# Inverse root ahead of the last mask step, parts stored ahead of initial keys, masks by sequence, value stack cleared in pieces

## The diff under test

GpSimd computes the inverse root of block 0 ahead of the last mask step and waits for it; the root of block 1 stays behind that step. SyncE stores all parts of block 0's queries and keys ahead of the four stores of the initial keys, and waits for those only where it reads them back. The odd masks are filled and waited for by sequence: half of the first sequence's goes from VectorE to ScalarE, between its high part of the weights and of `x`; VectorE does the rest in four pieces. GpSimd clears the value stack in 8 memsets in place of one, and makes the parts of the maxima ahead of the low weights of the same step. The maxima of block 1 are transposed at step 31 in place of 30.

```diff
--- before.py
+++ after.py
@@ -117,7 +117,7 @@
 
 
     V_AT = {5: (0, 0), 6: (0, 1), 20: (1, 0), 21: (1, 1)}
-    ROWS_AT = {10: [("c", 0)], 17: [("m", 0)], 30: [("m", 1)]}
+    ROWS_AT = {10: [("c", 0)], 17: [("m", 0)], 31: [("m", 1)]}
     MAX_FROM = {9: 0, 22: 1}
     MAX_STEP = 2
     QB = 32
@@ -253,7 +253,7 @@
         s_identb = sem("identity_bf16_done")
         s_qfill = sem("query_stack_filled")
         s_rowq = sem("query_row_steps")
-        s_kmask = sem("odd_key_masks_stored")
+        s_kmask = [sem(f"odd_key_masks{s}_stored") for s in range(SEQ)]
         s_kmd = sem("even_key_masks_stored")
         s_kiz = sem("key_init_cleared")
         s_qkh = sem("qk_weights_high")
@@ -307,7 +307,7 @@
         s_dve = sem("dve_chain")
 
         NSTK = (3, 4)
-        KEY_FILLS = 2
+        KEY_FILLS = (3, 2)
         NPST = sum(len(rows) for rows in Q_ROWS + K_ROWS)
         HALF = HG * DH // 2
 
@@ -443,6 +443,8 @@
                     sp.wait_ge(sem, 16 * (NSTK[b] - 2))
                 sp.dma_start(KS[STACK, 1, :, s, :], keys[:, :, own]).then_inc(sem, 16)
                 if b == 0:
+
+                    sp.wait_ge(s_kid, 16 * len(sum(K_ROWS, ())))
                     sp.dma_start(KS[STACK, 0, :, s, 0:WIN], stacked(ki_dram)).then_inc(s_kis[s], 16)
                 sp.dma_start(KS[STACK, 0, :, s, WIN:L], keys[:, :, s * L:(s + 1) * L - WIN]).then_inc(sem, 16)
 
@@ -473,18 +475,16 @@
             fill_even_masks(0, H // 2)
             fill_even_masks(H // 2, H)
             load_weights(1)
-            store_parts(0, 0)
+            store_parts(0, 0, 1, 2)
 
             sp.wait_ge(s_ki, 4)
             for a in range(NPART):
                 store_rows(ki_dram, kip, a, K_ROWS[a], s_kid)
-            store_parts(0, 1, 2)
-
-            sp.wait_ge(s_kmask, KEY_FILLS)
+
             sp.wait_ge(s_qfill, 2)
             sp.wait_ge(s_pst[0], 16 * NPST)
-            sp.wait_ge(s_kid, 16 * len(sum(K_ROWS, ())))
             for s in range(SEQ):
+                sp.wait_ge(s_kmask[s], KEY_FILLS[s])
                 load_stacks(0, s)
             store_parts(1, *range(NPART))
 
@@ -623,14 +623,16 @@
             mask_step(odd, 2 * WIN - 1, -2, 1, 2)
             mask_step(top_rows, -1 - first_q, 1, -1, 3)
             mask_step(top_rows, WIN + first_q, -1, 1, 4)
+            pool.wait_ge(s_const, 1)
+            pool.wait_ge(s_mask, 5)
+            front_rstd(0)
+            pool.wait_ge(s_rstd, 1)
             pool.wait_ge(s_mask, 5)
 
             pool.affine_select(out=maskb[top_rows, :], in_=maskb[top_rows, :], compare_op=ALU.is_ge, fill=1.0,
                                base=M_ROW - ODD_END - 1, pattern=[[0, L]], channel_multiplier=-1).then_inc(s_mask, 1)
-            pool.wait_ge(s_const, 1)
             pool.wait_ge(s_rowq, 3)
             pool.wait_ge(s_mask, 6)
-            front_rstd(0)
             front_rstd(1)
 
             pool.wait_ge(s_qkh, 1)
@@ -639,8 +641,9 @@
             key_init_parts()
 
             def values_cleared():
-                pool.memset(V[:, :, :], 0.0).then_inc(s_vz, 1)
-                pool.wait_ge(s_vz, 1)
+                for u in range(SEQ * NQ):
+                    pool.memset(V[:, u, :], 0.0).then_inc(s_vz, 1)
+                pool.wait_ge(s_vz, SEQ * NQ)
                 for i in range(HG):
                     d0 = (i * DH + HALF) % (2 * HALF)
                     pool.memset(V[:, :, i * P:(i + 1) * P].rearrange("p u (g y) -> p u g y", y=HG * DH)[:, :, :, d0:d0 + DH],
@@ -649,6 +652,9 @@
             for n in range(UNITS):
                 if n == 0:
                     route_groups()
+                for use in beside[n]:
+                    if use[0] == "max" and use[2] == MAX_FILLS - 1:
+                        max_parts(use[1])
                 if n in HIGH_AT:
                     weights_low(HIGH_AT[n])
                 if n == 0:
@@ -656,9 +662,6 @@
                 if n == COMBINE_AT:
                     route_parts()
                     selection()
-                for use in beside[n]:
-                    if use[0] == "max" and use[2] == MAX_FILLS - 1:
-                        max_parts(use[1])
                 for w in weighted_at[n]:
                     low(w)
                 if n == PARTS_AT + 1:
@@ -1005,7 +1008,7 @@
             def values(b, s):
 
                 if b == 0:
-                    act.wait_ge(s_vz, 1)
+                    act.wait_ge(s_vz, SEQ * NQ)
                     act.wait_ge(s_viz, 1)
                     act.wait_ge(s_vinit, 16)
                     diag = (V[0:WIN, s * NQ, :].rearrange("p (i x) -> p i x", x=V_STEP)[:, :, 0:P]
@@ -1047,6 +1050,13 @@
                                      row_q[:, :].rearrange("p (a q) -> p a q", a=1)
                                      .broadcast_to([P, (h1 - h0) * NT * 2, WIN]), copy).then_inc(s_qfill, 1)
 
+            def fill_odd_masks(s, h0, h1):
+
+                act.wait_ge(s_mask, 6)
+                nc.scalar.activation(KS[:, 1, h0:h1, s, :],
+                                     maskb[:, :].rearrange("p (a r) -> p a r", a=1)
+                                     .broadcast_to([P, h1 - h0, L]), copy).then_inc(s_kmask[s], 1)
+
             def silu(n):
 
                 act.wait_ge(s_gr, n + 1)
@@ -1077,6 +1087,7 @@
             fill_queries(0, H // 2)
             act.wait_ge(s_wf, 16)
             nc.scalar.activation(qk_hi[:, :], WF[:, 0:2 * P], copy).then_inc(s_qkh, 1)
+            fill_odd_masks(0, 0, H // 2)
             front_high(0)
             weights_high(0)
             front_high(1)
@@ -1139,12 +1150,12 @@
                               row_qb[:, :].rearrange("p (a q) -> p a q", a=1)
                               .broadcast_to([P, (h1 - h0) * NT * 2, WIN])).then_inc(s_qfill, 1)
 
-            def fill_odd_masks(h0, h1):
+            def fill_odd_masks(s, h0, h1):
 
                 dve.wait_ge(s_mask, 6)
-                v.tensor_copy(KS[:, 1, h0:h1, :, :].rearrange("p h s r -> p (h s) r"),
+                v.tensor_copy(KS[:, 1, h0:h1, s, :],
                               maskb[:, :].rearrange("p (a r) -> p a r", a=1)
-                              .broadcast_to([P, (h1 - h0) * SEQ, L])).then_inc(s_kmask, 1)
+                              .broadcast_to([P, h1 - h0, L])).then_inc(s_kmask[s], 1)
 
             def front_part3(i):
 
@@ -1322,11 +1333,13 @@
             front_low(0)
             front_low(1)
             front_rest(0, 0)
+            fill_odd_masks(0, H // 2, 3 * H // 4)
             front_rest(0, 1)
+            fill_odd_masks(0, 3 * H // 4, H)
             front_part3(0)
             front_part3(1)
-            fill_odd_masks(0, H // 2)
-            fill_odd_masks(H // 2, H)
+            fill_odd_masks(1, 0, H // 2)
+            fill_odd_masks(1, H // 2, H)
             routing = (route_group_tops, route_groups_taken, route_group_mask, route_expert_tops,
                        route_experts_taken, route_sums, route_weights)
             for n in range(UNITS):
```

## The program it belongs to

```python
xn = layernorm(x)
# attention: 16 heads of 8, every query sees the 64 keys up to its own; 63 initial keys stand ahead
k_pad = concatenate([last_k_init, xn @ Wk.T]); v_pad = concatenate([last_v_init, xn @ Wv.T])
scores = einsum('blhd,blwhd->blwh', q, k_pad[:, idx]) * dh ** -0.5
attn = softmax(scores, axis=2) ; att = einsum('blwh,blwhd->blhd', attn, v_pad[:, idx]) @ Wo.T
# experts: sigmoid router, 4 of 8 groups, 8 of 32 experts, plus a shared one of twice the width
routed = einsum('tei,ehi->th', silu(h @ w_gate) * (h @ w_up) * combine, w_down)
shared = silu(h @ sh_gate.T) * (h @ sh_up.T) @ sh_down.T
out = x + att + routed + shared
```

## The kernel as it stood

| | before |
|---|---|
| time, median of 3 | 145.95 us |
| the profiled execution's own time | 146.96 us |
| its span on the slowest core (core 7) | 144.1 us |
| spans of the 8 cores | 140.7 to 144.1 us |
| TensorE busy | 130.1 us (90%) |
| VectorE, ScalarE, GpSimd busy | 95.7, 89.0, 86.5 us |
| share of TensorE in the chain that ended last | 65% |
| share of transfers in that chain | 10%, of which KS<-k_dram 7% |
| mean granted clock, dies 0 and 1 | 1.000, 0.988 |

### One profiled run, no edit

One profiled execution on the slowest core, in us unless ns is written; L12 is line 12 of the kernel. 1 busy time (PEld: TensorE's weight loads), 2 busy tenths in 40 slices (PEclk: granted clock), 3 DMA queues, 4 the chain that ended last, 5 costly groups with the idle time before them and its releaser, 6 DMA issues.

```text
span 144.1 us, 4328 instructions; the slowest of 8 cores (140.7 to 144.1 us)
## 1 busy us (share of the span) xinstructions
PE 130.1 (90%) x1744; PEld 97.4 (68%) x1744; DVE 95.7 (66%) x215; ACT 89.0 (62%) x167; POOL 86.5 (60%) x105
## 2 busy tenths in 40 slices
PE   5999959595979999998999999999998799899990
PEld 5998825482766767675777787777675575677770
DVE  4886989997549986456557374568886257437351
ACT  7668753499145635659858897614344447888840
POOL 7866799808953695595764630924838263566630
PEclk9999999999689999999999999999999999999998
DMA  4899992799999610120004390840100000000003
GB/s 144 184 229 187 247 344 75 185 197 185 225 280 247 189 74 0 17 106 0 5 9 114 86 212 19 245 58 13 51 0 0 5 9 0 5 5 5 0 0 146
DMA packets 20848, 14.76 MB, mean 102 GB/s; under 512 B 6751, under 2 KB 18910, under 8 KB 20830
## 3 DMA queue, kind: packets, MB, share of 16 engines
q1 hardware_dynamic: 19822, 11.95, 36.2%
q10 hardware_dynamic: 1008, 2.56, 6.2%
HBM read 9.27 MB, written 3.77 MB: 91 GB/s over the span
## 4 chain that ended last, share of the span: by engine, by line
PE 65%; DMA 10%; POOL 5%; SPq 5%; ACT 5%; issue 5%; DVE 2%; POOLq 0%; ACTq 0%; DVEq 0%
PE pR L685 8%; PE pR L687 8%; PE pR L686 8%; DMA KS<-k_dram 7%; PE pO L685 7%; PE pR L872 6%; PE pC L792 6%; PE pO L687 5%; PE pO L686 5%; PE pF L849 5%; PE pF L755 5%; SPq L413 4%; DMA k_dram<-KP 3%; DVE X L1171 2%; POOL maskb L618 2%
## 5 line engine op out<-in xcount | busy, mean ns | idle before, releaser
L590 POOL TENSOR_TENSOR HL<-HID,HH 128x512 fp32r<-128x512 f32 x34 | 43.9, 1292 | 41.5 <-ACT HH L1064 41.4
L1056 ACT ACTIVATE SG<-pR 128x512 f32<-128x512 f32 x34 | 20.3, 598 | 34.4 <-PE pR L687 34.4
L685 PE MATMUL pR<-xh,gu_hi 128*128 128x512 f32 x68 | 30.0, 442 | 3.7 <-DVE HID L1259 3.7
L1269 DVE TENSOR_TENSOR HID<-HID,pC 128x512 f32<-128x512 f32 x32 | 21.9, 684 | 14.2 <-PE pC L792 14.2
L1259 DVE TENSOR_TENSOR HID<-pR,SG 128x512 f32<-128x512 f32 x34 | 23.5, 690 | 8.2 <-PE pR L687 6.6
L687 PE MATMUL pR<-xh,gu_lo 128*128 128x512 f32 x68 | 27.3, 402 | 0.0
L686 PE MATMUL pR<-xl,gu_hi 128*128 128x512 f32 x68 | 27.2, 400 | 0.0
L1064 ACT ACTIVATE HH<-HID 128x512 fp32r<-128x512 f32 x34 | 21.4, 628 | 0.0
L1248 DVE TENSOR_REDUCE NM<-pF 128x5 f32<-128x480 f32 (+1 forms) x26 | 15.9, 645 | 7.8 <-PE pF L755 7.8
L1072 ACT ACTIVATE PT<-pF 128x512 f32<-128x512 f32 x32 | 17.5, 597 | 5.1 <-PE pF L849 5.0
L685 PEld LDWEIGHTS pR<-xh,gu_hi 128*128 128x128 f32 x68 | 13.0, 191 | 8.7 <-issue 4.3
(11 more groups left out here) (130 smaller groups left out, 191.3 us busy)
## 6 DMA issues: line engine op xcount, KB each, us to landing
w_raw<-w_experts ACTq DMA_DIRECT2D x6, 384.0 KB, 6.1
QS<-q_dram SPq DMA_DIRECT2D x4, 384.0 KB, 7.0
KS<-k_dram SPq DMA_DIRECT2D x4, 384.0 KB, 8.4
KS<-k_dram SPq DMA_DIRECT2D x4, 288.0 KB, 9.5
k_dram<-KP SPq DMA_DIRECT2D x4, 256.0 KB, 5.8
w_raw<-w_experts SPq DMA_DIRECT2D x2, 384.0 KB, 7.4
KS<-maskb SPq DMA_DIRECT2D x2, 384.0 KB, 6.1
q_dram<-QP SPq DMA_DIRECT2D x2, 384.0 KB, 6.5
```

Source lines behind the costliest of these rows:

```text
L590: pool.tensor_tensor(HL[:, n % HH_SLOTS, :], HID[:, n % HID_SLOTS, :], HH[:, n % HH_SLOTS, :].bitcast(f32), ALU.subtract).then_inc(s_hl, 1)
L685: nc.tensor.matmul(dst, hi, m_hi, start=start, stop=False)
L1056: nc.scalar.activation(silu_at(n), gate_bank(n)[:, :], ACT.Silu).then_inc(s_sg, 1)
L1269: v.tensor_tensor(h, h, pC[:, :], ALU.mult).then_inc(s_hid, 1)
```

## Expected

TensorE, busy in 90% of the span, was taken as the bound, so time could come only from its gaps: 1.3 + 1.2 = 2.5 us off 145.95 gives 143.45, say 143.4 us, range 142.2 to 145.2.

## On the chip

Run time went down by 1.4%.

| | before | after |
|---|---|---|
| time, median | 146.02 us (145.81 to 146.24, 4 runs) | 143.95 us (143.66 to 144.45, 4 runs) |
| ratio | | 0.9862, 95% interval 0.9829 to 0.9894 |
| the profiled execution's own time, its slowest core's span | 146.96 us, 144.1 us | 144.06 us, 141.4 us |
| TensorE idle before the transposition of block 1's maxima | 1.53 us | none |
| first maxima matmul, mean of 8 cores | 35.46 us | 35.80 us |

The account below looks back on a forecast made before the run.

Parts of the forecast that it names:

- the gap ahead of the transposition of block 1's maxima: TensorE's 1.53 us idle before the second block's maxima are transposed: parts ahead of weights, transposition one step later, 1.2 us gained.
- the gap at the first maxima: TensorE's 1.81 us wait for the first sequence's key stack: earlier stores and read-back, less costs, net 1.3 us gained.
- its way to a slower kernel: Saturated transfers from the mask copies on: key stack 1.5 us later, last scores held 0.7 us, 146.9 us; slower 0.09.
- The front: Before the first high part: ScalarE's quarter of the odd masks, 1.8 us against 1.41 us idle, makes it some 0.4 us late.

## Review

### Why the prediction was right in the time, and wrong in one of its two terms

The forecast was 143.4 us in a range of 142.2 to 145.2, faster; measured were 143.95 us, a gain of 2.07 us where 2.5 were forecast. That the time came so near is in part luck: of the two terms of the sum, one gave more than it was put at and the other gave nothing.

**The main cause.** The gain is the gap ahead of the transposition of block 1's maxima. TensorE stood idle there for 1.53 us on every core, until GpSimd had made the low weights and then the parts of the maxima. With the parts ahead of the weights and the transposition one step later there is no wait. With this part alone put into the kernel before, the mean span of a core is 140.28 us in place of 142.00. The whole change without this part has 142.46 us, where the kernel before had 142.28 us on the same chip, and a ratio of 1.004 (0.9997 to 1.0082) in time. The whole change has 140.70 us. The reading of the rows was right here: what was in front of the parts, that nothing else would hold them, and that little is lost behind. The term was put at 1.2 us for fear of the row transfers having no slack. The whole gap of 1.53 us went, and the part alone took 1.72 us off the mean span. With the parts ahead of the weights but the transposition not yet one step later, 0.42 us of idle time were left and the mean span was 1.05 us shorter.

**The step that failed.** The forecast took 1.3 us from the gap at the first maxima: the last parts of queries and keys would land about 2 us earlier with the initial keys stored behind them, so that the key stack is read back from 22 us in place of 24.14. On average of the cores the last part was indeed issued at 16.93 us in place of 19.58. But the read-back began at 23.29 us in place of 23.57, the first stack landed at 34.8 us in place of 34.9, and the first maxima came at 35.80 us in place of 35.46. With the store order alone put back, the last part was issued at 20.10 us, the read-back began at 23.86 us, the stack landed at 35.0 us and the first maxima came at 35.71 us, with the same ratio and mean span as the whole change. The earlier issue did not move the landing by as much: from the last store's issue to the read-back, which waits for it to land, it took 4.0 us before and 6.4 us after. This is the DMA part of the timeline from 12 to 40 us after the change, 0.7 us for each digit, a nine for 90% or more:

```profile
DMA  9999989999999997100488888799999369999999
```

and the same core with the store order put back:

```profile
DMA  9999999999999972006799899677885999999999
```

The transfers are dense from the first part's store at 13 us until about 23 us, whichever stores are issued first. The forecast had named saturated transfers as its way to a slower kernel, but the term of 1.3 us was worked out as if the landing followed the issue.

**What the first gap looks like by core.** The forecast read it on one core, the slowest, where TensorE waited 1.81 us for the key stack. Before the change four of the eight cores had no idle time there: two came at 34.5 us, and two at 35.9 us after a stretch at half the clock. So taking the whole wait off the slowest core, which came at 36.34 us, would have left two others at 35.9 us: an estimate of 0.4 us for the slowest of eight. After the change four have none again, at 35.25 to 36.39 us: their granted clock falls by half for some 3 us, from 27 to 29 us on. Windows of core 0 after the change, where the column behind the engines' busy times is the granted clock:

```profile
28.00:30.00 2.00, 2.00 (x6) 1.52 (x6) 1.57 (x13) 1.46 (x6) 0.00 (x0) 0.50 0.87 197
```

and of core 5, the same stretch:

```profile
28.00:30.00 2.00, 2.00 (x12) 1.73 (x11) 1.97 (x18) 1.34 (x5) 0.97 (x2) 1.00 0.82 201
```

Core 0 needs 8.93 us from its matmul at 26.32 us to the first maxima; core 5, at full clock, does the same in 7.59 us and then waits 1.04 us. The other three at full clock wait 0.71 to 1.20 us. On these four the last transfer of the stack landed at 35.2 to 36.1 us, 0.2 us ahead of the first maxima, so it is the stack that they wait for. After the change a core either waits for the key stack or loses about as much to the clock of 1.2 GHz.

**The front.** The forecast's cost there, 0.4 us late, was of the right order at the first high part (9.32 us on average in place of 9.07), but not for its reason. It set ScalarE's fill of 1.8 us against 1.41 us of idle time on core 7; the other seven cores had 1.87 to 2.84 us. With the fill undone the first high part came at 9.27 us, and with the early root undone at 9.25 us, and neither changed the ratio or the mean span beyond the scatter. The first high part is late also where the front's weights land late: on core 5 ScalarE waited 1.85 us for them, on other cores from nothing to 1.62 us. The cost that the forecast passed over runs through the second load of expert weights, which stands in the queue behind the mask: the chain of waits of core 5 after the change, in order of time, reads

```profile
11.07 8.05 DMA w_raw<-w_experts
...
20.65 0.69 DVE HID L1270
21.34 1.13 DVE GR L1215 x9
22.50 0.69 DVE HID L1270
23.19 2.64 DVE GR L1221
```

The second high part of the expert weights came at 18.43 us on average after the change and at 17.30 us before. With the early root undone it came at 17.54 us and the first maxima at 35.50 us in place of 35.80, which the mean span does not show (140.55 against 140.70 us).

**The clearing in pieces.** The forecast left it out of the sum. It had a target: VectorE's step on 64 elements of `GR` took 1.86 us, until the single memset of the value stack ended, and TensorE waited 1.85 us behind it. Before the change, on core 7:

```profile
21.32 3.73 POOL L642 MEMSET V<- 128x4352 f32 x1
...
23.24 1.86 DVE L1210 TENSOR_SCALAR GR<-GR 128x64 f32<-128x64 f32 x1
...
26.95 0.47 PE L685 MATMUL pR<-xh,gu_hi 128*128 128x512 f32 x1 [1.85 <-DVE HID L1259]
```

After the change, on core 5:

```profile
21.76 4.00 POOL L645 MEMSET V<- 128x544 f32 x8
...
23.11 2.71 DVE L1221 TENSOR_SCALAR GR<-GR 128x64 f32<-128x64 f32 x1
...
27.66 0.47 PE L688 MATMUL pR<-xh,gu_hi 128*128 128x512 f32 x1 [2.70 <-DVE HID L1270]
```

The step still ends with the last piece, at 25.82 us, the piece at 25.76 us, and on all eight cores likewise; TensorE waits 2.1 to 2.7 us there, where it waited 1.85. The Trainium skill's page "SBUF — State Buffer", section "Who interferes with whom", states that a VectorE operation in a two-port mode, which a `tensor_scalar` can enter, contends with GpSimd: whichever issues first holds the shared ports for its whole instruction, and the other is fully blocked. The trace agrees that VectorE is held up. It does not show it coming in at the end of one of the first seven memsets, as a hold of one instruction would allow: it began 1.35 us after the first of them and ended with the last. The memset in one piece was not tried with the rest of the change, so what the pieces cost or bring is not known.

**What stays open.** In the profiled execution every core of the whole change has a wait of 0.40 us of TensorE for VectorE near 72 us, which the kernel before doesn't have. It is gone with ScalarE's fill undone, and stays with the maxima part, the store order or the early root undone. Core 5 after the change:

```profile
71.27 0.39 PE L795 MATMUL pC<-CTP,SEL 96*128 96x512 bf16 x1
...
72.13 0.69 DVE L1280 TENSOR_TENSOR HID<-HID,pC 128x512 f32<-128x512 f32 x1 [0.92 <-PE pC L795]
...
72.88 0.39 PE L795 MATMUL pC<-CTP,SEL 96*128 96x512 bf16 x1 [0.40 <-DVE HID L1280]
```

In this stretch VectorE starts each addition 0.48 to 0.51 us after the start of its product, but one of them 0.86 or 0.87 us after. The kernel before has this late step too, on every core, but one product further on (70.97 us on core 5), and TensorE does not wait behind it. After the change it comes one product sooner (71.27 us), and TensorE's next product waits for its sum. It is at the later place in the kernels with two fills of odd masks in VectorE's program and at the sooner one in those with four; with ScalarE's fill undone VectorE has five, and none of these steps is late. So its place goes with VectorE's fills by sequence, and it would explain why the whole change gains 1.2 us between the first maxima and the second attention and the maxima part alone 1.6. Why one step is late was not found.

Nor is it settled whether the rest of the change costs something in all: without the maxima part its mean span lies 0.18 us above the kernel before on the same chip, and the whole change lies 0.42 us above the maxima part alone, but those two did not run side by side. In time the maxima part alone took 1.34 us off the median beside it (145.60 to 144.26 us), the whole change 2.07 us; the intervals of the two ratios, 0.9842 to 0.9984 and 0.9829 to 0.9894, do not separate them.

### What to carry to other kernels

A wait that stands on every core at the same place, with its releaser in the same row, was the safe term here: 1.53 us became 1.7 us of the mean span. A wait that only some cores have is bounded by what the others do at that place; read all cores before it goes into the sum. And where the transfers are dense, ask when the last of them can land, not when it can be issued: here 3.2 us of earlier issue moved the read-back by 0.6 us.

### What the runs showed of the hardware

Eight memsets issued back to back by GpSimd blocked a VectorE `tensor_scalar` of 64 elements as one memset of the same size did: it took 2.12 to 2.71 us over the cores, in place of 1.86, and ended within 0.06 us of the last of them, and the pieces together took 4.00 us in place of 3.73. The granted clock fell to 0.50 (1.2 GHz) for about 3 us on four of eight cores after TensorE had been idle for 2.1 to 2.5 us, and before the change on two of eight, where it had been idle for 1.85 us on all of them; matmuls of 512 columns then took 0.63 us in place of 0.40. The three cores with the longest idle time there after the change, 2.7 us, kept the full clock, so the length of the idle time alone does not decide it.
